# A new instruction order for the FFN half of a one-core language-model block, with six of seven left taps on ScalarE

**Profile.** The page is one execution under the profiler, slowest core; times in us unless marked ns, Lnnn a source line. Parts: engine busy times, 40 slices in busy tenths (PEclk is TensorE's granted clock), DMA queues, the critical chain, the costliest instruction groups (busy, mean ns, idle before and its releaser), DMA issues.

```text
span 318.9 us, 3863 instructions
## 1 busy us (share of the span) xinstructions
PE 258.7 (81%) x1287; PEld 155.2 (49%) x1287; DVE 244.0 (77%) x413; ACT 202.5 (64%) x336; POOL 156.9 (49%) x147
## 2 busy tenths in 40 slices
PE   1937799999999999979957589787977878697264
PEld 0702276767767667666613245442534426244153
DVE  4769733877878778655299789998899988979673
ACT  3502722587687876958997688849498495876201
POOL 2000523269797897857483942373623636345402
PEclk9999999999999999995995979999899979979859
DMA  6500000001230321303012040010010100101103
GB/s 223 229 0 0 1 2 0 0 0 23 46 68 2 68 41 25 68 0 66 3 26 39 0 67 2 0 66 1 2 66 0 66 3 23 43 1 68 59 7 132
DMA packets 22212, 12.24 MB, mean 38 GB/s; under 512 B 17216, under 2 KB 21568, under 8 KB 21936
## 3 DMA queue, kind: packets, MB, share of 16 engines
q1 hardware_dynamic: 22192, 11.99, 14.0%
HBM read 3.60 MB, written 4.19 MB: 24 GB/s over the span
## 4 chain that ended last, share of the span: by engine, by line
PE 44%; DVE 37%; ACT 9%; issue 5%; POOL 2%; DMA 1%; SPq 0%; DVEq 0%; ACTq 0%; POOLq 0%
PE bank L343 9%; DVE pre L1128 6%; PE bank L431 6%; PE bank L366 6%; DVE r L1136 6%; DVE y_norm L1163 5%; DVE hid_q L1163 4%; PE bank L329 4%; PE bank L468 3%; PE bank L328 3%; DVE ht L1149 3%; PE bank L308 3%; DVE pre L1121 2%; PE bank L353 2%; ACT hid L716 2%
## 5 line engine op out<-in xcount | busy, mean ns | idle before, releaser
L431 PE MATMUL bank<-xs_t,w1t 128*128 128x512 f16 x256 | 70.9, 424 | 18.4 <-ACT hid L719 14.0
L814 POOL TENSOR_TENSOR hid<-hid,count 128x1024 f32<-128x1024 f32 x16 | 37.5, 2361 | 39.2 <-ACT hid L596 39.2
L431 PEld LDWEIGHTS bank<-xs_t,w1t 128*128 128x128 f16 x256 | 26.2, 107 | 56.4 <-ACT hid L719 17.4
L869 POOL TENSOR_TENSOR pre<-pre,wa 128x511 f32<-128x511 f32 x24 | 30.0, 1267 | 35.3 <-DVE pre L1128 31.3
L687 ACT ACTIVATE pre<-bank,cb,cws 128x512 f32<-128x512 f32 x56 | 44.1, 787 | 1.1 <-PE bank L431 0.3
L1128 DVE SCALAR_TENSOR_TENSOR pre<-bank,cws,pre 128x511 f32<-128x511 f32 x56 | 39.8, 745 | 6.5 <-ACT pre L687 5.9
L716 ACT ACTIVATE hid<-pre 128x1024 f32<-128x1024 f32 (+1 forms) x32 | 33.0, 1032 | 13.0 <-POOL pre L869 4.6
L1136 DVE TENSOR_REDUCE r<-hid 128x512 f32<-128x4096 f32 x8 | 35.4, 4419 | 5.4 <-ACT hid L719 5.4
L343 PE MATMUL bank<-v_blk,hid 128*128 128x68 f32 x256 | 35.7, 299 | 2.4 <-DVE y_norm L1030 2.3
L343 PEld LDWEIGHTS bank<-v_blk,hid 128*128 128x128 f32 x256 | 34.7, 214 | 5.6 <-DVE y_norm L1030 3.0
L366 PE MATMUL bank<-wp,y_t 128*128 128x256 f32 x128 | 32.4, 383 | 0.0
(11 more groups left out here) (147 smaller groups left out, 480.5 us busy)
## 6 DMA issues: line engine op xcount, KB each, us to landing
out<-h SPq DMA_DIRECT2D x7, 512.0 KB, 2.8
hid<-in_w SPq DMA_DIRECT2D x2, 1024.0 KB, 7.6
wa<-in_w_attn SPq DMA_DIRECT2D x1, 768.0 KB, 4.6
out<-h SPq DMA_DIRECT2D x2, 256.0 KB, 3.0
wp<-in_w_proj SPq DMA_DIRECT2D x1, 256.0 KB, 8.8
emb<-in_emb SPq DMA_DIRECT2D x1, 128.0 KB, 2.2
r<-in_ck SPq DMA_DIRECT2D x2, 64.0 KB, 2.0
xs_t<-x_half SPq DMA_TRANSPOSE x8, 4.3
```

Of the source, the lines that this page charges most:

```text
L431: mm = nc.tensor.matmul(bank[c % 4][:, :], w1t[:, j, c * P:(c + 1) * P], xs_t[:, b, a, :, j, :], start=(j == 0 and a == 0), stop=(j == DC ...
L814: nc.gpsimd.tensor_tensor(e, e, count[:, r:r + 1, :].broadcast_to([P, 2, T]), ALU.mult).then_inc(s["weighted"], 1)
L869: nc.gpsimd.tensor_tensor(pre[:, c % 4, 1:T], pre[:, c % 4, 1:T], side[SIDE.index(c)][:, 1:T], ALU.add).then_inc(s["side_added"], 1)
```

**Timings so far.**

| what | us |
|---|---|
| median of 3 runs (lowest to highest) | 318.93 (318.74 to 319.01) |
| the profiled execution | 320.69 |
| its span | 318.9 |
| TensorE busy in the span | 258.7 (81%) |
| VectorE busy | 244.0 (77%) |
| ScalarE busy | 202.5 (64%) |
| GpSimd busy | 156.9 (49%) |
| granted TensorE clock, mean over the span | 0.939 of full |

**Task.**

```python
def act_quant(x):
    scale = 127.0 / jnp.clip(jnp.max(jnp.abs(x), axis=-1, keepdims=True), 1e-05)
    return jnp.clip(jnp.round(x * scale), -128, 127) / scale
...
def bit_linear(x, w):
    xq = x + jax.lax.stop_gradient(act_quant(x) - x)
    wq = w + jax.lax.stop_gradient(weight_quant(w) - w)
    return jnp.einsum('bsd,hd->bsh', xq, wq)
...
h = bit_linear(x, w1)                                  # 256 -> 1024
h = depthwise_conv1d(h.transpose(0, 2, 1), conv_w, conv_b)   # 3 taps along the sequence
h = h.transpose(0, 2, 1)
h = jax.nn.silu(h)
return bit_linear(h, w2)                               # 1024 -> 256
...
h = level_embedding(x) * 0.15
h = h + attention(_layernorm(h, axis=-1))
h = h + ffn(_layernorm(h, axis=-1))
```

**Modification.** The left tap of chunk 4 moves from VectorE to ScalarE and GpSimd, so that chunk 0 alone keeps it on VectorE. The multiplication that makes the output scale (`ht[..., 4]`) moves from VectorE to ScalarE, and the clip of the top reads its 128x4 operand from PSUM and no longer from SBUF. The shared counting semaphores of the taps, the expansion, SiLU and the contraction become one for each chunk, pair or half. The order of the FFN half and of the passage is written anew on all engines: on VectorE the last rounding step of a batch comes ahead of three taps of the batch two later, and the other taps lie between the top, the scale and the rounding steps; the contraction is in two halves; the passage interleaves taps with the normalisation and quantisation of the last attention batches one by one. The core of the diff (removed lines are left out in most places, and the long lists of the passage are cut):

```diff
 VC = HC - 1
-SIDE = (1, 2, 3, 5, 6)
+SIDE = (1, 2, 3, 4, 5, 6)
...
             quantise_gate xq_ready x_hi_ready x_lo_ready xt_ready
-            p_psum p_copied conv_psum tap_mid tap_left tap_right side_ready side_added silu_ready
-            top_ready top_psum top_col hs_chain hs_psum hid_rounded
-            o_psum o_copied finish_gate out_ready last_out
+            p_copied conv_psum silu_last top_ready top_psum top_col hs_chain out_scale hs_psum hid_rounded
+            finish_gate out_ready last_psum last_out
         """
         s = {n: sem(n) for n in names.split()}
+        p_psum = [sem(f"p_psum_{c}") for c in range(HC)]
+        tap_mid = [sem(f"tap_mid_{c}") for c in range(VC)]
+        tap_right = [sem(f"tap_right_{c}") for c in range(VC)]
+        tap_left = {c: sem(f"tap_left_{c}") for c in PLAIN}
+        side_ready = {c: sem(f"side_ready_{c}") for c in SIDE}
+        side_added = {c: sem(f"side_added_{c}") for c in SIDE}
+        silu_ready = [sem(f"silu_ready_{q}") for q in range(HC // 2)]
+        o_psum = [sem(f"o_psum_{u}") for u in range(2)]
+        o_copied = [sem(f"o_copied_{u}") for u in range(2)]
 
...
+                        pe.wait_ge(s["wq_ready"], 2)
+                        pe.wait_ge(s["exp_ready"], SC * B)
+                        pe.wait_ge(s["row_max_ready"], TT * B)
+                n, before = (c - 4, b) if c >= 4 else (c + 4, b - 1)
+                if n == VC:
+                    wait(pe, s["silu_last"], before + 1)
                 else:
-                    wait(pe, s["tap_right"], VC * b + (c - 3 if c > 3 else c - 2))
+                    wait(pe, tap_right[n], before + 1)
+                    if n in SIDE:
+                        wait(pe, side_ready[n], before + 1)
                 for j in range(DC):
                     for a in range(2):
...
+            def contract(b, r, u):
+                pe.wait_ge(s["hid_rounded"], 4 * b + 4)
+                wait(pe, o_copied[u], b)
+                if b == 0:
+                    pe.wait_ge(s["h1_ready"], 2 * B)
+                for t in (2 * u, 2 * u + 1):
+                    o = bank[6 + u][:, (t % 2) * D:(t % 2 + 1) * D]
+                    for c in range(HC):
+                        mm = nc.tensor.matmul(o, hid_q[r][:, c, t * P:(t + 1) * P], w2t[:, c, :],
+                                              start=(c == 0), stop=(c == HC - 1))
+                mm.then_inc(o_psum[u], 1)
 
...
+            def feed(i, par):
 
                 live = stages(i)
+                if live[0] and i < B - 1:
+                    contract(i, par, 0)
+                if live[2]:
+                    expand(i + 2, 5)
                 if live[1]:
                     turn_top(i + 1)
                 if live[2]:
                     expand(i + 2, 6)
+                    expand(i + 2, 7)
                 if live[1]:
                     spread_scale(i + 1, 1 - par)
                 if live[2]:
+                    convolve(i + 2)
+                if live[3]:
+                    expand(i + 3, 0)
+                    expand(i + 3, 1)
+                if live[0] and i < B - 1:
+                    contract(i, par, 1)
+                if live[3]:
+                    for c in range(2, 5):
                         expand(i + 3, c)
...
+            gather_values(B - 2, 0, 0)
+            for c in range(SC):
+                score_cols(B - 1, c)
+            gather_values(B - 2, 0, 1)
             for c in range(4):
                 expand(0, c)
...
+            project(B - 2, 0)
             expand(0, 6)
+            turn_y(B - 2, 0, 1)
+            gather_values(B - 1, 1, 0)
             expand(0, 7)
+            gather_values(B - 1, 1, 1)
+            project(B - 2, 1)
             expand(1, 0)
             expand(1, 1)
+            gather_values(B - 1, 1, 2)
             convolve(0)
...
+            def left_tap(b, c):
+                if b == 0:
+                    act.wait_ge(s["conv_ready"], 1)
+                act.wait_ge(p_psum[c], b + 1)
+                wait(act, side_added[c], b)
+                nc.scalar.activation(side[SIDE.index(c)][:, 1:T], bank[c % 4][:, 0:T - 1], ACT.Copy,
+                                     scale=cws[:, c, 0:1]).then_inc(side_ready[c], 1)
+            def middle_tap(b, c):
+                if b == 0:
+                    act.wait_ge(s["conv_ready"], 1)
+                act.wait_ge(p_psum[c], b + 1)
+                wait(act, silu_ready[(c // 2 + 2) % 4], b + c // 4)
                 nc.scalar.activation(pre[:, c % 4, :], bank[c % 4][:, :], ACT.Identity, bias=cb[:, c:c + 1],
...
+            def copy_last(b):
+                act.wait_ge(p_psum[VC], b + 1)
+                wait(act, s["conv_psum"], b)
+                nc.scalar.activation(p_copy[:, :], bank[VC % 4][:, :], ACT.Copy).then_inc(s["p_copied"], 1)
+            def silu(b, r, q):
...
+                if b < 2:
+                    act.wait_ge(s["y_psum"], TT * (B - 1 + b))
+                    act.wait_ge(s["wq_ready"], 2)
+                for c in range(2 * q, min(2 * q + 2, VC)):
+                    act.wait_ge(tap_right[c], b + 1)
                     if c in SIDE:
+                        act.wait_ge(side_added[c], b + 1)
                 wait(act, s["hid_rounded"], 4 * (b - 2) + q + 1)
                 k = 2 * (q % 2)
                 n = min(2, VC - 2 * q)
...
+            def silu_last(b, r):
+                if b < 2:
+                    act.wait_ge(s["wq_ready"], 2)
+                act.wait_ge(s["conv_psum"], b + 1)
+                wait(act, s["hid_rounded"], 4 * (b - 2) + 4)
+                nc.scalar.activation(pair(r, HC // 2 - 1)[:, 1, :], bank[VC % 4][:, :], ACT.Silu,
+                                     bias=cb[:, VC:HC]).then_inc(s["silu_last"], 1)
+            def output_scale(b, r):
+                act.wait_ge(s["hs_chain"], 2 * b + 1)
+                nc.scalar.activation(ht[:, r, 4, :], ht[:, r, 1, :], ACT.Copy,
+                                     scale=wscale[:, 1:2]).then_inc(s["out_scale"], 1)
+            def put_o(b, r, u):
+                act.wait_ge(s["out_scale"], b + 1)
+                act.wait_ge(o_psum[u], b + 1)
+                wait(act, s["out_ready"], b)
+                for t in (2 * u, 2 * u + 1):
+                    o = nc.scalar.activation(o_copy[:, t, :], bank[6 + u][:, (t % 2) * D:(t % 2 + 1) * D], ACT.Copy,
+                                             scale=ht[:, r, 4, t:t + 1])
+                o.then_inc(o_copied[u], 1)
+            def feed(i, par):
                 live = stages(i)
+                if live[2]:
+                    middle_tap(i + 2, 6)
+                    silu(i + 2, par, 2)
+                if live[3]:
+                    left_tap(i + 3, 1)
+                    middle_tap(i + 3, 0)
+                    middle_tap(i + 3, 1)
+                if live[2]:
+                    silu_last(i + 2, par)
+                    silu(i + 2, par, 3)
+                if live[0] and i < B - 1:
+                    put_o(i, par, 0)
+                if live[3]:
+                    left_tap(i + 3, 2)
+                    left_tap(i + 3, 3)
+                    middle_tap(i + 3, 2)
+                    left_tap(i + 3, 4)
                 if live[1]:
+                    output_scale(i + 1, 1 - par)
+                if live[3]:
+                    middle_tap(i + 3, 3)
+                if live[0] and i < B - 1:
+                    put_o(i, par, 1)
+                if live[3]:
+                    silu(i + 3, 1 - par, 0)
+                    middle_tap(i + 3, 4)
+                    left_tap(i + 3, 5)
+                    left_tap(i + 3, 6)
+                    copy_last(i + 3)
...
+                    middle_tap(i + 3, 5)
+                    silu(i + 3, 1 - par, 1)
+            for c in range(SC):
+                exponent(B - 1, 1, c)
+            for t in range(3):
                 layer_norm(B - 3, t)
+            middle_tap(0, 0)
...
+            def add_side(b, c):
+                pool.wait_ge(side_ready[c], b + 1)
+                pool.wait_ge(tap_right[c], b + 1)
                 nc.gpsimd.tensor_tensor(pre[:, c % 4, 1:T], pre[:, c % 4, 1:T], side[SIDE.index(c)][:, 1:T],
+                                        ALU.add).then_inc(side_added[c], 1)
...
+            def feed(i, par):
 
                 live = stages(i)
+                if live[-1] and i - 1 < B - 1:
                     finish(i - 1)
...
+            def left_outer(b, c):
+                dve.wait_ge(tap_mid[c], b + 1)
+                V.scalar_tensor_tensor(pre[:, c % 4, 1:T], bank[c % 4][:, 0:T - 1], cws[:, c, 0:1],
+                                       pre[:, c % 4, 1:T], ALU.mult, ALU.add).then_inc(tap_left[c], 1)
+            def right_outer(b, c):
+                dve.wait_ge(tap_mid[c], b + 1)
+                if c in PLAIN:
+                    dve.wait_ge(tap_left[c], b + 1)
+                V.scalar_tensor_tensor(pre[:, c % 4, 0:T - 1], bank[c % 4][:, 1:T], cws[:, c, 2:3],
```

(224 more changed lines are left out.)

296 lines of the change are left out of this document (92 added, 204 removed).

**Effect.** The edit saved 10.4% of the run time.

The kernel after takes 285.72 us (median of 4 runs, 284.79 to 286.63) against 318.97 us before: 33.3 us less, ratio 0.896, with a 95% interval from 0.892 to 0.900. The profiled execution took 286.63 us and its span is 284.8 us. The prediction was 301 us with a range of 295 to 310. Single executions of one kernel lie up to 4 us apart (317.19 to 321.19 us for the kernel before), so medians are compared, and a difference of two traces can be 1 to 2 us off them.

The account below looks back on a forecast made before the run. VectorE was taken to bound the FFN half and ScalarE to fill the passage: 318.9 us less 16.8 us over seven periods and 1.0 us in the passage gave 301.1 us, predicted as 301 us, range 295 to 310 us.

Parts of the forecast that it names:

- The step that failed: the passage: Passage into the FFN half: ScalarE busy 14.97 of 15 us, so finer interleaving shortens it little; 1 us taken.
- VectorE as the bound of the FFN half: FFN half, seven periods of 19.4 us: VectorE bounds them, busy 17.07 us in a batch of 18.6 us.
- The loads after: Per FFN batch after the change: VectorE 15.3 us, ScalarE 14.9 us; three engines near 15 us.
- the tiny scale on ScalarE: Output scale moved to ScalarE in each batch: an estimated 0.2 us, beside a left tap of 0.75 us.
- The idle time kept: FFN batch: of 2.3 us beyond VectorE's work, 1.7 us stays, giving a period of 17.0 us.
- The output scale: VectorE, each FFN batch: 1.07 to 2.18 us though only four columns; 1.07 us comes off VectorE.
- The tail: Behind the last top: same chain of top, scale, rounding and last contraction; gives nothing.
- The way to the other side: FFN half: fixed order out of step by 2.5 us a batch, period 19.6 us, about 320 us; chance of slower 0.05.
- the seven distances: Top to top in the FFN half, first to eighth search: 136.1 us before, 7 x 2.4 = 16.8 us saved.

**Why the prediction came out too high.**

**The main cause of the outcome** is the order, and half of it is the passage from the attention half into the FFN half. With the passage alone put back in its old order the kernel took 302.2 us and no longer 285.7, so the new passage is worth 16.5 of the 33.3 us behind the other changes; from before to after the second top comes 12.5 us earlier. The rest lies in the FFN half, where the new order and the moved work need each other: the old order with the moved work took 317.5 us, the new order without it 297.0 us, both together 285.7 us.

**The step that failed: the passage.** The prediction saw ScalarE busy for 14.97 of 15 us in the window from 150 to 165 us, took the passage as bound by ScalarE and gave it 1 us. The window was full, the passage was not: from ScalarE's first tap at 132.23 us to the second top at 184.27 us ScalarE was busy for 42.2 of 52.0 us, with its idle stretches of 3.4, 1.6 and 3.0 us all outside of that window. After the change the stretch between the same landmarks has 42.1 us of work in 42.4 us. With 3 us more ahead of its start (the first tap comes at 129.4 us and no longer at 132.2), the second top comes 12.5 us earlier by the two traces. The bound was named rightly, but it was 9.8 us away, and what kept it away was a fixed order that puts long work in front of a short instruction that ScalarE waits for: a chain of normalisation steps with nothing beside it (3.4 us), a search of 4.4 us on VectorE ahead of two right taps (1.6 us), and the quantisation of an attention batch on GpSimd ahead of a side addition (3.0 us). That the passage's order carries the gain is shown by putting it back; which of the many exchanges in it does was not tried.

**VectorE as the bound of the FFN half: only half right.** The prediction took the 17.07 busy us of an 18.6 us batch as the sign that VectorE's work set the pace, and credited the lighter VectorE. It had read the busy time of a short batch and set it against the mean length of 19.4 us: the last four take 20.1, 18.6, 20.1 and 20.1 us, and in the long ones VectorE is busy for up to 18.5 us, with an output scale of 2.18 us in each. With the work moved and the old order kept, the kernel took 317.5 us, 0.3% under the kernel before, and VectorE was busy for just 15.4 of 18.8 us. The pace was also set by a ring over VectorE, GpSimd and ScalarE: the search, the right taps behind it, their side additions, GpSimd's residual addition of the batch before, and 8.4 us of ScalarE's work without a gap up to the SiLU that the next search needs. Putting the residual addition ahead of three side additions, and nothing else, brought the old order with the moved work from 317.5 to 306.3 us and from 18.8 to 16.2 us a batch, against 16.1 in the kernel after. It also brought the kernel before to 312.3 us, where up to 4.7 of the 6.7 us can be shorter waits of the output scale. The other way round, the new order without the moved work took 297.0 us, 17.1 us a batch, with VectorE 99% busy. Each of the two bounds hid the gain from the other.

**The loads after: right.** The prediction gave VectorE 15.3 us and ScalarE 14.9 us of work in a batch; measured are 15.4 and 15.0. Its estimate of 0.2 us for the tiny scale on ScalarE named no row; the scale took 0.28 to 0.36 us there. **The idle time kept: mis-sized.** It kept 1.7 us of VectorE's idle time in each batch, 17.0 us from top to top; measured are 15.8 us once and 16.1 us four times, with 0.7 us idle. The distances summed to 20.8 us less, where 16.8 were forecast; the last of them is 13.8 us, since no further batch has its taps there, and the first 21.2 us, since it holds the deferred end of the attention work.

**The output scale: its busy time was read rightly, its nature was not seen.** The prediction took it as 1.07 to 2.18 us of work on four columns. It is 0.2 us of work, and a wait until a GpSimd instruction ends. With the scale on VectorE again and the clip reading SBUF, all else as after, the scale lasted 1.07 to 1.09 us in seven of eight batches and ended 0.03 us behind GpSimd's addition, and the kernel took 290.2 us, 4.5 us more; of the 1.07 us a batch only 0.2 to 0.6 us came through in the middle of the FFN half. The Trainium skill states on its page "SBUF — State Buffer", section "Who interferes with whom", that VectorE and GpSimd share a pair of SBUF ports, that `tensor_scalar` can enter a mode that takes both ports, and that the one that comes second blocks until the other's instruction ends. The trace agrees on the wait (the scale ended at 197.92 us and GpSimd's addition at 197.89 us); it shows no ports. The clip that reads PSUM took 0.16 us in all eight batches after, also where GpSimd was busy.

**The tail: right.** The time behind the last top was taken as unchanged; it is 18.9 us, 19.1 before. **The way to the other side** (the engines out of step with each other, 19.6 us from top to top, 320 us) did not come about: VectorE waits just 0.4 us in a batch for ScalarE's taps.

The 16.3 us between the forecast sum (301.1) and the measured span (284.8) are 12.1 us of the passage, 4.0 us of the seven distances and 0.1 us of the tail, up to rounding.

**What to carry to other kernels.**

Look for a bound over the whole stage, from a landmark to the same landmark, and list the idle stretches of the engine that is named: a window in which it is full proves nothing for its neighbourhood. Where the period is longer than the busiest engine's work by more than a small wait, follow one period backward through all engines until it comes back to its start, and ask which instruction in that ring merely stands in the queue in front of the one that is needed; moving it ahead can be worth more than moving work: here one addition put ahead of three others took 11.2 us off, and the left tap, scale and clip taken off VectorE had brought 1 us. Test taking work off and changing the order both singly and together, since here moved work worth 1 us alone was worth 11.3 us behind the new order.

**What the runs showed of the hardware that was not expected.**

A VectorE `tensor_scalar` from SBUF to SBUF on 128x4 elements took 0.20 us when GpSimd was idle, about 1.07 us when it started in the second of two side additions, and up to 2.18 us when it started just behind the beginning of GpSimd's residual addition (2.35 us). In the kernel before it ended with GpSimd: the scale that began at 247.72 us ended at 248.79 us, and GpSimd's additions, begun at 246.27 us, ran 2.49 us to 248.76 us. The clip, also a `tensor_scalar` from SBUF to SBUF on 128x4, waited in the same way where it came early in an addition: 0.75 and 0.81 us in two batches of the kernel with scale and clip put back, each ending 0.03 us behind the first of two additions that stood back to back, so a waiting VectorE instruction gets in between two GpSimd instructions. Reading its operand from PSUM it took 0.16 us in all eight batches after. The reciprocal between the clip and the scale, SBUF to SBUF on the same four columns, took 0.18 us throughout, also with GpSimd running.
